# A state-space stage with its dt series in one run, its gate ahead of the convolution taps, square sums on column groups, and a feed-forward block begun inside the last gate

## The chip, the cores and the metric

One Trainium2 chip, one core of it. The time is the device time of one execution in microseconds, given as the median of several runs; a profiled execution gives the trace. TensorE does the matmuls, VectorE and ScalarE work on SBUF and PSUM, GpSimd does small powers.

## The reference

32 sequences of 32 tokens with 256 channels, float32, go through two blocks of cross attention, a mixer and a feed-forward layer each. The change lies in the second block's last two layers:

```python
xn = layernorm(x) * ln_w + ln_b
z, xBC, dt = split(xn @ in_proj_w.T, [512, 512 + 768])
xBC = silu(causal_depthwise_conv(xBC, conv_w, 4 taps) + conv_b)
xs, B, C = split(xBC, [512, 640])
dt = softplus(dt + dt_bias)                 # 8 heads
h = h * exp(dt * A) + dt * xs * B;  y = h @ C     # scan over the 32 tokens
y = (y + D * xs) * silu(z)
y = y * rsqrt(mean(y * y) + eps) * norm_w
x = x + y @ out_proj_w.T
x = x + (silu(x @ wg.T) * (x @ wu.T)) @ wd.T      # after a layer norm; hidden size 768
```

## The kernel before

Each engine has its own program, written out by hand in the order in which it runs; a step waits on the counters of the others (`wait_ge`), and the table `ORDER` names the steps of each engine. The order within an engine is thus fixed, and an instruction that waits holds up all behind it.

The 1024 tokens are 8 tiles of 128. The state-space stage takes them in two rounds of 4 tiles (512 tokens, `r` = 0 and 1). Instead of a step-by-step scan, a round computes the decays between tokens of a sequence as exp of a cumulative-sum matmul and multiplies a masked score matrix:

- TensorE: `scan_bc_dt` (chunks xbc4 and xbc5, which are B and C, with the small dt matmuls between), `scan_xbc` (chunks 0 to 3 of xs), `scan_cum` (needs X), `scan_z`, `scan_scores` (B times C on tiles of 32 columns), `scan_rows` (16 transposes of xs, L1893), `scan_y` (128 matmuls on 32-row tiles), `scan_project` (y times the output weights) and `scan_square`. A chunk is two matmuls 128x512; each float32 matmul has two records in the trace. All matmuls have line L1489, the transposes of the norm L1502.
- ScalarE: `conv_input` copies a chunk into a padded buffer (L868) and makes the last tap (L869); `dt_exp` (L883); the decays (L893); silu of conv and gate (L874, L878); `skip` (D times xs, L908); `squares` (L913).
- VectorE: three more taps per chunk (`tap`, L1359); softplus of dt as a polynomial: dt_raw L1364, abs and max L1367 and L1368, dt_2e L1370, ..., dt_p15 L1378, then `series`, 7 dependent steps (L1382), dt L1396, dtA L1399, and X L1408, which is dtA spread against a triangle; `scan_states` (L1418 to L1425); `scan_gate` (L1434, L1440) adds y and the skip and multiplies by silu(z), which makes ya and yz; `scan_mean_square` L1445; `scan_out` L1451 adds the result to x. Layer-norm statistics and normalisation of round 1 (L1248 to L1260) stand within round 0.

In both rounds the seven `series` steps alternate with taps, one each. In round 1 the gate of round 0 follows dtA. TensorE puts the output of round 0 between chunks 2 and 3 of round 1; round 1's output comes after its own gate, with the square sums (four matmuls with a single moving column of ones, accumulated over 4 chunks, for each of 4 tiles) between projections.

The feed-forward block takes pairs of tiles, p = 0 to 3: norm, four transposes to bank 6, evacuation (L699), 12 matmuls 128x256 into gate banks 0 to 2 and 12 into up banks 3 to 5, silu (L926), product (L1474), 12 matmuls down into bank 7, residual (L1478). It starts after round 1's last residual `x3`; all four pairs run through `ffn_tensor`, `ffn_scalar` and `ffn_vector`, the first three in a loop, and pair p + 1's norm runs within pair p.

Of the kernel before, what the change touches and what calls it, by code (L numbers as in the profile page):

```python
# [107 lines left out]
        xr0 xr1 xr2 xr3 tap0_4 tap1_4 tap2_4 dt_raw dt_abs dt_pos dt_2e dt_r dt_s dt_s2 dt_p15 tap0_5 dt_p13 tap1_5  # L108
        dt_p11 tap2_5 dt_p9 tap0_0 dt_p7 tap1_0 dt_p5 tap2_0 dt_p3 tap0_1 dt_p1 tap1_1 dt tap2_1 dtA X tap0_2 tap0_3
        tap1_2 tap1_3 tap2_2 tap2_3""",  # L110
    "scan_out_tensor": """
        G xs0 xs1 xs2 xs3 y out0 sq0 out1""",
    "scan_out_scalar": """
        xD0 xD1 xD2 xD3 square0 square1""",
# [107 lines left out]
def perceiver_kernel(nc, I, out):  # L222
# [4 lines left out]
    with ctx:  # L227
# [142 lines left out]
        def out_bank(r, i):  # L370
            return bank[i][:, 0:D] if r else bank[4 + i // 2][:, (i % 2) * D:(i % 2 + 1) * D]
# [317 lines left out]
        def _(act):  # L689
# [167 lines left out]
            def scan_in_scalar(r):  # L857
# [52 lines left out]
            def squares(r):  # L910
                for i in range(2):
# [9 lines left out]
            act.sem_inc(AT5.sem, AT5.round())  # L921

            def ffn_scalar(p, nxt):
                for n in range(3):
                    act.wait_ge(*PE5.after(f"g{n}", p))
                    nc.scalar.activation(sg5[:, 2 * n:2 * n + 2, :], view(bank[n], "p (c t) -> p c t", c=2), ACT.Silu, scale=1.0 / 127.0)\  # L926
                        .then_inc(AC5.done(f"silu{n}"), 1)
# [3 lines left out]
            xnT_evac(PT5, AT5, xnT5, bank[6], "xnT", "tr", 0)  # L931
            with act.Fori(0, NPAIR - 1) as p:
                ffn_scalar(p, p + 1)
# [4 lines left out]
        def _(dve):  # L938
# [423 lines left out]
            def step_widths(r):  # L1362
# [5 lines left out]
                nc.vector.tensor_scalar_max(dts["m"], dts["d"], 0.0).then_inc(VI4.done("dt_pos"), 1)  # L1368
                dve.wait_ge(*AI4.after("dt_exp", r))
# [15 lines left out]
            def scan_in_vector(r):  # L1385
                for k in range(3):
                    tap(r, k, 4)
                step_widths(r)
                if r == 0:
                    scan_stats(1)  # L1390
                for i, (k, c) in enumerate(((0, 5), (1, 5), (2, 5), (0, 0), (1, 0), (2, 0), (0, 1))):
                    tap(r, k, c)
                    series(r, 13 - 2 * i)
                tap(r, 1, 1)
                dve.wait_ge(*VI4.after("dt_p1", r))
                nc.vector.scalar_tensor_tensor(dt4[r], dts["p"], 2.0, dts["m"], ALU.mult, ALU.add).then_inc(VI4.done("dt"), 1)  # L1396
                tap(r, 2, 1)
# [3 lines left out]
                if r == 0:  # L1401
                    scan_norm(1)
# [634 lines left out]
```

## Time and profile before

| | |
|---|---|
| median of 3 runs | 729.96 us (728.36 to 734.89) |
| profiled execution | 725.66 us, its span 723.9 us |
| busy in the span | TensorE 632.6 us (87%), VectorE 334.7, ScalarE 223.3, GpSimd 53.8 |
| chain that ended last | TensorE 69%, issue 11%, VectorE 9%, ScalarE 6% |
| state-space stage, 536 to 652 us | TensorE busy 91.3 of 116 us, VectorE 61.1, ScalarE 44.4, mean granted clock 0.86 |
| feed-forward block, 652 to 724 us | TensorE busy 67.7 of 72 us, mean granted clock 0.95 |

The busy shares are averages over many stages. The stage at hand is read from its own timeline: which engine an idle stretch of TensorE waits for, and what that engine did in the meantime. The granted clock is the share of 2.4 GHz that TensorE was allowed: 0.50 is 1.2 GHz.

### The profile page before, as it was taken

The page shows a single profiled execution, that of the slowest core. Times are in us where ns is not written, and L with a number is a line of the kernel's source. Part 1 is how long each engine was busy: PE and PEld are TensorE (multiplying, and loading weights), DVE is VectorE, ACT ScalarE, POOL GpSimd, SP SyncE. Part 2 cuts the span into 40 slices and gives each one's busy share as a digit, 9 for nine tenths or more (in the row PEclk, how much of TensorE's full clock was granted, in tenths as well). Part 3 has the DMA queues.
Part 4 walks back from the last instruction along what each step waited for, and adds up shares of the span by engine and source line. Part 5 has one row for each costly group of instructions (what it writes and reads, how often), then busy time and mean ns, then how long its engine had stood idle before and what let it go on. Part 6 is the DMA issues. An engine that isn't in the chain of part 4 may idle for free.

```text
span 723.9 us, 11678 instructions
## 1 busy us (share of the span) xinstructions
PE 632.6 (87%) x3896; PEld 460.8 (64%) x3896; DVE 334.7 (46%) x912; ACT 223.3 (31%) x509; POOL 53.8 (7%) x72
## 2 busy tenths in 40 slices
PE   4687877899899999699999999999996977779998
PEld 2355444455699888558658757865863546467886
DVE  2457566444321112428527716825948463632221
ACT  1162534614111111124334334323324641611110
POOL 1001010002100001400000000200101000000000
PEclk9999989879999999999999999999998898967999
DMA  9916199910268992270610430330000000000000
GB/s 270 320 36 185 42 343 367 261 39 30 87 211 301 305 345 79 66 234 2 176 44 0 125 93 0 109 109 1 0 1 1 0 2 1 2 1 2 14 14 29
DMA packets 54015, 76.86 MB, mean 106 GB/s; under 512 B 5429, under 2 KB 42646, under 8 KB 53982
## 3 DMA queue, kind: packets, MB, share of 16 engines
q1 hardware_dynamic: 52446, 72.23, 32.1%
q0 software_dynamic: 1536, 4.20, 1.7%
q8 instruction: 19, 0.31, 0.2%
q14 instruction: 14, 0.11, 0.1%
HBM read 68.26 MB, written 8.16 MB: 106 GB/s over the span
## 4 chain that ended last, share of the span: by engine, by line
PE 69%; issue 11%; DVE 9%; ACT 6%; DMA 2%; POOL 2%; SPq 0%; POOLq 0%; DVEq 0%; ACTq 0%
PE ps L1489 62%; PE ps L1794 2%; DMA big<-expert_in 2%; DVE big L1359 2%; PE ps L1502 2%; PE ps L1811 2%; POOL big L640 1%; ACT L759 1%; DVE big L450 1%; ACT big L744 1%; DVE big L1293 1%; PE ps L1689 1%; ACT L717 1%; DVE big L1315 1%; ACT big L759 1%
## 5 line engine op out<-in xcount | busy, mean ns | idle before, releaser
L1489 PE MATMUL ps<-big 128*128 128x256 f32 (+13 forms) x3432 | 586.6, 349 | 46.8 <-DVE big L1440 10.0
L1489 PEld LDWEIGHTS ps<-big 128*128 128x128 f32 (+6 forms) x3432 | 406.8, 173 | 192.1 <-issue 92.1
L835 ACT ACTIVATE big<-ps,big 128x257 f32<-128x257 f32 x64 | 30.4, 476 | 73.7 <-DVE big L1298 43.7
L1502 PE MATMUL ps<-big 128*128 128x128 f32 x80 | 16.6, 354 | 29.9 <-DVE big L450 20.8
L1192 DVE TENSOR_TENSOR big<-big,ps 128x512 f32<-128x512 f32 x16 | 11.0, 688 | 68.0 <-ACT big L801 68.0
L459 POOL TENSOR_TENSOR big<-big 128x2 f32<-128x2 f32 x20 | 14.3, 716 | 326.6 <-DVE big L443 326.4
L1293 DVE TENSOR_REDUCE big<-ps 128x1 f32<-128x257 f32 x64 | 27.1, 423 | 20.7 <-PE ps L1489 20.7
L1359 DVE SCALAR_TENSOR_TENSOR big<-big 128x512 f32<-128x512 f32 x36 | 26.2, 748 | 20.5 <-ACT big L869 20.4
L699 ACT COPY big<-ps 128x512 f32<-128x512 f32 x20 | 11.7, 585 | 75.6 <-PE ps L1502 75.6
L1502 PEld LDWEIGHTS ps<-big 128*128 128x128 f32 x80 | 11.6, 175 | 36.5 <-DVE big L450 17.3
L1273 DVE TENSOR_SCALAR big<-ps 64x256 f32<-64x256 f32 x32 | 13.3, 417 | 38.9 <-ACT big L828 38.9
L1307 DVE SCALAR_TENSOR_TENSOR big<-big,ps 128x192 f32<-128x192 f32 x64 | 26.5, 414 | 4.5 <-PE ps L1489 3.8
L1315 DVE COPY big<-ps 128x256 f32<-128x256 f32 x64 | 26.8, 418 | 1.0 <-PE ps L1811 1.0
L1794 PE MATMUL ps<-big 128*128 128x128 f32 x128 | 25.2, 277 | 1.5 <-DVE big L1300 1.5
L797 ACT COPY big<-ps 128x256 f32<-128x256 f32 x16 | 6.0, 372 | 66.2 <-PE ps L1689 66.2
L1811 PE MATMUL ps<-big 128*128 128x128 f32 x128 | 24.6, 273 | 1.4 <-DVE big L1307 1.4
L839 ACT COPY big<-ps 128x256 f32<-128x256 f32 x64 | 23.3, 364 | 4.3 <-PE ps L1794 4.0
L1300 DVE TENSOR_SCALAR big<-big 128x257 f32<-128x257 f32 x64 | 22.9, 357 | 2.3
L1794 PEld LDWEIGHTS ps<-big 128*128 128x128 f32 x128 | 16.7, 140 | 10.0 <-DVE big L1300 4.7
L926 ACT ACTIVATE big<-ps 128x512 f32<-128x512 f32 x12 | 7.2, 597 | 46.9 <-PE ps L1489 46.9
L1474 DVE TENSOR_TENSOR big<-big,ps 128x512 f32<-128x512 f32 x12 | 8.2, 687 | 28.8 <-PE ps L1489 28.8
L450 DVE TENSOR_SCALAR big<-big 128x256 f32 (+1 forms) x40 | 16.3, 450 | 10.0 <-POOL big L459 9.7
(168 smaller groups left out, 441.3 us busy)
## 6 DMA issues: line engine op xcount, KB each, us to landing
big<-in_e_gu SPq DMA_DIRECT2D x16, 1024.0 KB, 7.5
big<-in_ctx_N SPq DMA_DIRECT2D x16, 768.0 KB
big<-in_ctx_T SPq DMA_DIRECT2D x16, 514.0 KB
big<-in_e_dn SPq DMA_DIRECT2D x16, 512.0 KB, 8.8
big<-in_ctx_T SPq DMA_DIRECT2D x16, 257.0 KB
big<-in_ctx_last SPq DMA_DIRECT2D x8, 384.0 KB
expert_in<-big SPq DMA_DIRECT2D x1, 2944.0 KB, 19.2
big<-expert_in SPq DMA_DIRECT2D x16, 128.0 KB, 6.4
```

Of the source, the lines that this page charges most:

```text
L450: nc.vector.tensor_scalar(dst(j), src(j), mv[:, j, 0:1], rstd[:, j:j + 1], ALU.subtract, ALU.mult).then_inc(V.done(f"{tag}_norm{j}"), 1)
L835: nc.scalar.activation(pr3[s % 4], bank[s % 2][:, 0:KEYS], ACT.Exp, bias=nmx3[:, s % 4:s % 4 + 1], accum_out=sm3[:, s % 4:s % 4 + 1]).then ...
L839: nc.scalar.copy(view(pT3[s % 2], "p a b -> p (a b)"), bank[2 + s % 2][:, 0:2 * P])\
L1293: nc.vector.reduce_max(nmx3[:, s % 4:s % 4 + 1], bank[s % 2][:, 0:KEYS], AX, negate=True)\
L1300: nc.vector.tensor_scalar_mul(pr3[u % 4], pr3[u % 4], rs3[:, u % 4:u % 4 + 1]).then_inc(VE3.done(f"norm{u}"), 1)
L1307: nc.vector.scalar_tensor_tensor(op3[u % 2][:, 0:DC], cLb[b // BT][:, b % BT, :], pr3[u % 4][:, KEYS - 1:KEYS], bank[4 + u % 2][:, 0:DC], ...
L1315: nc.vector.tensor_copy(oT3[:, b // BT, :, 4 * g:4 * g + 4, b % BT * S:(b % BT + 1) * S], view(bank[6 + u % 2][:, 0:2 * P], "p (c h s) -> ...
L1359: nc.vector.scalar_tensor_tensor(acc, xp[:, c, :, k:k + S], m_conv[:, c, k:k + 1], acc, ALU.mult, ALU.add)\
L1489: return nc.tensor.matmul(o, l, r, start=first, stop=last)
L1502: last = nc.tensor.transpose(bk[:, k * PW + j * P:k * PW + (j + 1) * P], rows[j][:, k * P:(k + 1) * P], ident)
L1794: last = nc.tensor.transpose(bank[2 + u % 2][:, c * P:(c + 1) * P], pr3[u % 4][:, c * P:(c + 1) * P], ident)
L1811: last = nc.tensor.transpose(bank[6 + u % 2][:, c * P:(c + 1) * P], op3[u % 2][:, c * P:(c + 1) * P], ident)
```

## The change

It moves instructions in three engines' programs and replaces the square sums. The diff, cut to its core (ScalarE, VectorE, TensorE; the `ORDER` table follows the same order):

```diff
-            return bank[i][:, 0:D] if r else bank[4 + i // 2][:, (i % 2) * D:(i % 2 + 1) * D]
+            return bank[(0 if r else 4) + i // 2][:, (i % 2) * D:(i % 2 + 1) * D]
...
-                for c in range(3):
+                for c in range(4):
                     conv_input(c)
                 if r:
                     squares(r - 1)
-                conv_input(3)
-                if r:
                     act.wait_ge(*PO4.after("y", r - 1))
...
             def squares(r):
+                square(r)
+                act.wait_ge(*PO4.after("sq", r))
+                nc.scalar.copy(sq4[:, 0, :], bank[6]).then_inc(AO4.done("sq_evac"), 1)
...
-            skip(NQUAD - 1)
-            squares(NQUAD - 1)
...
+            xnT_evac(PT5, AT5, xnT5, bank[0], "xnT", "tr", 0)
+            skip(NQUAD - 1)
+            ffn_silu(0, 0, 2)
+            squares(NQUAD - 1)
+            ffn_silu(0, 1, 4)
+            ffn_silu(0, 2, 2)
+            xnT_evac(PT5, AT5, xnT5, bank[6], "xnT", "tr", 1)
+            with act.Fori(1, NPAIR - 1) as p:
                 ffn_scalar(p, p + 1)
...
                 nc.vector.tensor_scalar_max(dts["m"], dts["d"], 0.0).then_inc(VI4.done("dt_pos"), 1)
+                tap(r, 1, 4)
+                tap(r, 2, 4)
                 dve.wait_ge(*AI4.after("dt_exp", r))
...
-                for k in range(3):
-                    tap(r, k, 4)
+                tap(r, 0, 4)
                 step_widths(r)
-                if r == 0:
-                    scan_stats(1)
-                for i, (k, c) in enumerate(((0, 5), (1, 5), (2, 5), (0, 0), (1, 0), (2, 0), (0, 1))):
-                    tap(r, k, c)
-                    series(r, 13 - 2 * i)
-                tap(r, 1, 1)
+                for i in range(13, 0, -2):
+                    series(r, i)
...
                 for k in range(TAPS - 1):
+                    tap(r, k, 5)
+                if r == 0:
+                    scan_stats(1)
+                for k in range(TAPS - 1):
+                    tap(r, k, 0)
+                    tap(r, k, 1)
+                if r == 0:
+                    scan_norm(1)
+                for k in range(TAPS - 1):
+                    if r and k == TAPS - 2:
+                        scan_mean_square(0)
                     tap(r, k, 2)
                     tap(r, k, 3)
...
-            norm_ffn(0)
+            norm_stats(dve, VN5, "ln", 0, tiles_of(0), 1e-5)
             scan_states(1)
+            norm_apply(dve, VN5, GN5, "ln", 0, tiles_of(0), lambda j: xn5[j])
             scan_gate(1)
...
+            ffn_hidden(0, 0, 2, 3)
+            scan_mean_square(1)
+            scan_out(1)
+            dve.wait_ge(*VO4.after("x3", 1))
+            norm_ffn(1)
+            ffn_hidden(0, 1, 4, 5)
+            ffn_hidden(0, 2, 2, 3)
+            ffn_out(0)
...
                 for c in range(4):
-                    last = mm(bank[6][:, j:j + 1], sq4[:, c, j * P:(j + 1) * P], K["ones"][:, 0:1], c == 0, c == 3)
-                if j == 3:
-                    last.then_inc(PO4.done("sq0"), 1)
+                    last = mm(bank[6][c * S:(c + 1) * S, :], K["ones"][:, 0:S], sq4[:, c, :])
+                last.then_inc(PO4.done("sq"), 1)
+
+            def scan_total(r):
+                pe.wait_ge(*AO4.after("sq_evac", r))
+                for j in range(4):
+                    last = mm(bank[7][:, j:j + 1], sq4[:, 0, j * P:(j + 1) * P], K["ones"][:, 0:1])
+                last.then_inc(PO4.done("total"), 1)
...
+            def scan_output(r):
+                pe.wait_ge(*VO4.after("yz1", r))
+                scan_project(r, 0)
+                scan_square(r)
+                scan_project(r, 1)
+                scan_project(r, 2)
+                scan_total(r)
+                scan_project(r, 3)
...
             scan_rows(1)
+            transpose_norm(VN5, PT5, bank[0], xn5, "tr", "ln", 0)
             scan_y(1)
...
+            pe.wait_ge(*AT5.after("xnT", 0))
+            ffn_up(0, 0, 2, 3)
+            scan_output(1)
+            ffn_up(0, 1, 4, 5)
+            pe.wait_ge(*VE5.after("h0", 0))
+            ffn_up(0, 2, 2, 3)
+            transpose_norm(VN5, PT5, bank[6], xn5, "tr", "ln", 1)
+            pe.wait_ge(*VO4.after("mean_square", 1))
+            ffn_down(0)
```

`ffn_silu`, `ffn_hidden`, `ffn_out`, `ffn_up` and `ffn_down` are the bodies of the former per-pair functions, with the banks as arguments. The square sums are now: `ones` with 32 columns against each squared chunk, into 32 partitions of bank 6 for each chunk; an evacuation to SBUF (`sq_evac`); and one matmul per tile that adds the 128 partitions, so the mean is divided by 32 more. Chunk xbc3 of round 1 stands ahead of the output of round 0.

VectorE in round 0 before, from dt_p15 (L1378) over the statistics to the first pairs of tap (L1359) and series step (L1382), of which there are seven:

```order
L1378 TENSOR_SCALAR big<-big 128x32
L1248 BN_STATS big<-big 128x6 x4
L1251 BN_AGGR big<-big 128x2 x4
L1253 TENSOR_SCALAR big<-big 128x4
L1254 TENSOR_SCALAR big<-big 128x4
L1359 SCALAR_TENSOR_TENSOR big<-big 128x512
L1382 SCALAR_TENSOR_TENSOR big<-big 128x32
```

The same place now, with series (L1393), dt (L1402), dtA (L1404), X (L1411) and then taps (L1368):

```order
L1389 TENSOR_SCALAR big<-big 128x32
L1393 SCALAR_TENSOR_TENSOR big<-big 128x32 x7
L1402 SCALAR_TENSOR_TENSOR big<-big 128x32
L1404 TENSOR_TENSOR big<-big 128x32
L1411 TENSOR_TENSOR big<-big 128x1024
L1368 SCALAR_TENSOR_TENSOR big<-big 128x512 x3
```

Seven taps, the statistics and the normalisation moved from ahead of X to behind it.

TensorE in round 1 before, from `scan_y(0)` to `scan_y(1)`: six matmuls of chunks 0 to 2, the output of round 0, the rest:

```order
L1489 MATMUL ps<-big 64x32 x128
L1489 MATMUL ps<-big 128x512 x6
L1489 MATMUL ps<-big 128x256 x8
L1489 MATMUL ps<-big 128x1 x16
L1489 MATMUL ps<-big 128x256 x8
L1489 MATMUL ps<-big 128x512 x12
L1489 MATMUL ps<-big 32x32 x16
L1893 MATMUL ps<-big 128x128 x16
L1489 MATMUL ps<-big 64x32 x128
```

And now:

```order
L1514 MATMUL ps<-big 64x32 x128
L1514 MATMUL ps<-big 128x512 x8
L1514 MATMUL ps<-big 128x256 x4
L1514 MATMUL ps<-big 32x512 x4
L1514 MATMUL ps<-big 128x256 x8
L1514 MATMUL ps<-big 128x1 x4
L1514 MATMUL ps<-big 128x256 x4
L1514 MATMUL ps<-big 128x512 x10
L1514 MATMUL ps<-big 32x32 x16
L1918 MATMUL ps<-big 128x128 x16
L1527 MATMUL ps<-big 128x128 x4
L1514 MATMUL ps<-big 64x32 x128
```

Two matmuls of chunk 3 moved ahead of the output, 16 one-column matmuls became four 32x512 and four one-column ones, and the norm's transposes (L1527) stand between `scan_rows` and `scan_y`.

TensorE after `scan_y(1)` now: the first eight of these are feed-forward matmuls, and the 20 are the last projection group and sixteen more of the feed-forward block:

```order
L1514 MATMUL ps<-big 128x256 x12
L1514 MATMUL ps<-big 32x512 x4
L1514 MATMUL ps<-big 128x256 x8
L1514 MATMUL ps<-big 128x1 x4
L1514 MATMUL ps<-big 128x256 x20
L1527 MATMUL ps<-big 128x128 x4
L1514 MATMUL ps<-big 128x256 x12
```

## Rows read from the trace of the kernel before

**Rows 1.** TensorE's largest waits, 536 to 724 us: line, releaser, total us, times, longest.

```profile
PE ps L1489 <- DVE big L1440: 10.0, 2, 7.2
PE ps L1489 <- DVE big L1408: 7.0, 1, 7.0
PE ps L1489 <- issue: 2.0, 1, 2.0
```

**Rows 2.** Timeline of round 0: start us, us, engine, line, operation, count, [idle before].

```profile
548.43 0.18 DVE L1370 TENSOR_SCALAR big<-big 128x32 f32<-128x32 f32 x1 [0.21 <-ACT big L883]
...
549.59 1.40 DVE L1248 BATCH_NORM_STATS2 big<-big 128x6 f32<-128x256 f32 x4
...
559.76 1.21 DVE L1408 TENSOR_TENSOR big<-big 128x1024 f32<-128x1024 f32 x1
```

**Rows 3.** Timeline of round 0, from X on.

```profile
560.89 4.05 DVE L1359 SCALAR_TENSOR_TENSOR big<-big 128x512 f32<-128x512 f32 x6
...
561.03 12.68 PE L1489 MATMUL ps<-big 128*128 128x512 f32 x52 [7.02 <-DVE big L1408]
...
573.24 0.35 PEld L1489 LDWEIGHTS ps<-big 128*32 128x32 f32 x32 [0.76 <-ACT big L878]
...
573.85 1.05 ACT L874 ACTIVATE big<-big 128x1024 f32<-128x1024 f32 x1
...
574.95 1.97 PE L1893 MATMUL ps<-big 128*128 128x128 f32 x16
```

**Rows 4.** VectorE's groups by shape, 545 to 566: count, busy us, mean ns, idle before.

```profile
L1359 DVE SCALAR_TENSOR_TENSOR big<-big 128x512 f32<-128x512 f32 x18 | 13.1, 747 | 2.5 <-ACT big L869 2.4
...
L1382 DVE SCALAR_TENSOR_TENSOR big<-big 128x32 f32<-128x32 f32 x7 | 1.3, 185 | 0.0
```

**Rows 5.** Stretches after pauses: window, its length, busy us by engine; granted clock is third-last.

```profile
561.00:567.00 6.00, 5.97 (x7) 2.53 (x8) 3.95 (x6) 0.60 (x1) 0.00 (x0) 0.50 0.00 0
601.33:604.70 3.37, 3.37 (x8) 2.75 (x9) 1.74 (x2) 1.03 (x1) 0.00 (x0) 0.50 0.00 0
653.72:659.30 5.58, 5.58 (x13) 4.46 (x14) 1.44 (x6) 0.60 (x1) 0.69 (x1) 0.50 0.01 1
```

**Rows 6.** Timeline of round 1, to the gate.

```profile
584.58 0.18 DVE L1370 TENSOR_SCALAR big<-big 128x32 f32<-128x32 f32 x1 [1.33 <-ACT big L883]
...
594.11 0.59 ACT L868 COPY big<-ps 128x512 f32<-128x512 f32 x1 [0.45 <-PE ps L1489]
...
596.14 1.28 DVE L1434 TENSOR_TENSOR big<-big,ps 128x512 f32<-128x512 f32 x2
```

**Rows 7.** Timeline of round 1, from output of round 0 to last silu.

```profile
601.33 23.52 PE L1489 MATMUL ps<-big 128*128 128x256 f32 x120 [7.25 <-DVE big L1440]
...
615.53 0.60 ACT L868 COPY big<-ps 128x512 f32<-128x512 f32 x1 [13.16 <-PE ps L1489]
...
618.96 0.60 ACT L893 ACTIVATE big<-ps 128x512 f32<-128x512 f32 x1 [1.68 <-PE ps L1489]
...
624.98 1.05 ACT L874 ACTIVATE big<-big 128x1024 f32<-128x1024 f32 x1
```

**Rows 8.** Timeline of the last gate and output.

```profile
629.87 2.94 PE L1489 MATMUL ps<-big 32*64 32x32 f32 x256 [1.76 <-DVE big L1425]
...
635.52 14.36 PE L1489 MATMUL ps<-big 128*128 128x256 f32 x64 [2.71 <-DVE big L1440]
...
648.85 0.16 DVE L1445 TENSOR_SCALAR big<-ps 128x4 f32<-128x4 f32 x1 [10.86 <-PE ps L1489]
...
653.01 0.59 ACT L699 COPY big<-ps 128x512 f32<-128x512 f32 x1 [13.93 <-PE ps L1502]
```

**Rows 9.** TensorE's one-column matmuls, 635 to 650.

```profile
L1489 PE MATMUL ps<-big 128*128 128x1 f32 x32 | 4.7, 269 | 0.0
```

**Rows 10.** Timeline: the first feed-forward residual.

```profile
672.97 0.69 DVE L1478 SCALAR_TENSOR_TENSOR big<-ps,big 128x512 f32 x1 [5.08 <-PE ps L1489]
```

**Rows 11.** Chain that ended last: one steady pair of the feed-forward block.

```profile
683.63 15.60 PE ps L1489 x72
```

More of the change, by code:

```diff
@@ L1443, in scan_mean_square @@
             def scan_mean_square(r):
[L1444 to L1445 removed]
+                dve.wait_ge(*PO4.after("total", r))
+                nc.vector.tensor_scalar(ssq, bank[7][:, 0:4], 1.0 / (S * DIN), 1e-5, ALU.mult, ALU.add).then_inc(VO4.done("mean_square"), 1)
             def scan_out(r):
@@ L1921, in scan_in_tensor @@
             def scan_in_tensor(r, between):
-                for c in range(3):
+                for c in range(4):
                     scan_xbc(r, c)
                 between()
-                scan_xbc(r, 3)
                 scan_cum(r, 0)
@@ L1931, in scan_in_tensor, with ffn_up, ffn_down @@
                 scan_scores(r)
-            def first_round_out():
-                pe.wait_ge(*VO4.after("yz1", 0))
-                scan_project(0, 0)
-                scan_project(0, 1)
-                for j in range(4):
-                    scan_square(0, j)
-                scan_project(0, 2)
-                scan_project(0, 3)
+            def scan_output(r):
[6 more added lines that the diff above has]
+                scan_project(r, 3)
+            def ffn_up(p, n, g, u):
+                for w, o, tag in ((f_g, g, "g"), (f_u, u, "u")):
+                    for c in (2 * n, 2 * n + 1):
+                        for k in range(2):
+                            last = mm(bank[o][:, (c % 2) * PW:(c % 2 + 1) * PW], w[:, k, c * P:(c + 1) * P], xnT5[:, k, :], k == 0, k == 1)
+                    last.then_inc(PE5.done(f"{tag}{n}"), 1)
+            def ffn_down(p):
+                for j in range(2):
+                    for c in range(6):
+                        if c % 2 == 0:
+                            pe.wait_ge(*VE5.after(f"h{c // 2}", p))
+                        last = mm(bank[7][:, j * D:(j + 1) * D], h5[:, c, j * P:(j + 1) * P], f_d[:, c, :], c == 0, c == 5)
+                last.then_inc(PE5.done("down"), 1)
             scan_bc_dt(0)
@@ L1968, in ffn_tensor @@
                     pe.wait_ge(*VE5.after(f"h{n}", p - 1))
-                    for w, o, tag in ((f_g, 0, "g"), (f_u, 3, "u")):
-                        for c in (2 * n, 2 * n + 1):
-                            for k in range(2):
-                                last = mm(bank[o + n][:, (c % 2) * PW:(c % 2 + 1) * PW], w[:, k, c * P:(c + 1) * P], xnT5[:, k, :], k == 0, k == 1)
-                        last.then_inc(PE5.done(f"{tag}{n}"), 1)
+                    ffn_up(p, n, n, 3 + n)
                 if nxt is not None:
@@ L1976, in ffn_tensor @@
                 pe.wait_ge(*VE5.after("x", p - 1))
-                for j in range(2):
-                    for c in range(6):
-                        if c % 2 == 0:
-                            pe.wait_ge(*VE5.after(f"h{c // 2}", p))
-                        last = mm(bank[7][:, j * D:(j + 1) * D], h5[:, c, j * P:(j + 1) * P], f_d[:, c, :], c == 0, c == 5)
-                last.then_inc(PE5.done("down"), 1)
-            transpose_norm(VN5, PT5, bank[6], xn5, "tr", "ln", 0)
-            with pe.Fori(0, NPAIR - 1) as p:
+                ffn_down(p)
+            with pe.Fori(1, NPAIR - 1) as p:
                 ffn_tensor(p, p + 1)
```

67 lines of the change are left out of this document (27 added, 40 removed).

## The prediction

> **What bounds the kernel now.** I read the waits of TensorE first. From 536 us, the end of the second attention block, to the end of the span, its three largest releasers are two places where VectorE is late, and one pause with no releaser [rows 1]. Then the timeline of the state-space stage says which VectorE work is late. In round 0 TensorE ends chunk xbc3 at 554.0 and stands 7.02 us for X, the product that the cumulative-sum matmul needs; X begins at 559.76 [rows 2, 3], because seven of its steps alternate with convolution taps. In round 1 it stands 7.25 us for the gated y, which queues behind the same alternation; the gate begins at 596.14 [rows 6, 7]. In the last gate it stands 2.71 us more, then does output and square sums to 648.85, and the feed-forward block can't start before the residual is in x: its first operand is evacuated at 653.01 [rows 8]. Last the clock: after each such pause TensorE resumes at 1.2 GHz (granted 0.50): 6.0 us after the first, 3.37 after the second, 5.58 at the start of the feed-forward block [rows 5]. So the stage is a chain of TensorE and VectorE in turns, and each TensorE pause is paid for twice.
>
> **Prices.** At full clock 36 matmuls of 256 columns take 15.60 us, 0.433 each [rows 11]; one of 512 columns is twice that, 0.866. A tap is 0.747 us, in a run of six 4.05, so 0.675 each when the next doesn't depend on it; a series step is 0.185 [rows 3, 4], and step by step in a dependent chain about 0.22 (five such steps, one of them a longer reciprocal, lie between 548.43 and 549.6 [rows 2]). Of the 14.2 us between 601.33 and 615.53 [rows 7], 16 projections are 6.9 and two 512-column matmuls 1.7; 3.37 us at half clock lost 1.7 [rows 5]; that leaves 3.9 for the 16 one-column square matmuls, 0.24 each. [Rows 9] has their records (two for each matmul, mean 269 ns, overlapping), which bounds it from above.
>
> **Part 1, the series in one go, round 0.** Two taps now stand before the step at 548.43, which moves to 549.3. Five steps of the chain take 1.15, seven series steps 1.55, dt and dtA 0.45: X runs 552.5 to 553.7, just ahead of TensorE's 554.0. The 7.02 us pause goes. What is late next is VectorE: after X it still has three dependent taps (2.3), statistics of the next tokens (1.9, as from 549.59 to the next step before), six taps (4.1), the normalisation (1.35) and six taps (4.05), so it ends at 567.4, where before it ended at 564.94 [rows 3]. ScalarE's last silu, 573.85 before [rows 3], then starts at 567.4. **Gain 6.4.** A wrong 0.3 us here costs 0.3.
>
> The gain has a price. TensorE runs through its matmuls by 563.2 and has only eight transposes until 568.5, so its clock should be low there, as after the 7 us pause, and the 16 transposes (1.97) and the next projections (5.5: from 576.9 to 582.4 before, being four 0.866 and eight small pairs) start at 1.2 GHz. Between nothing (if the scores and transposes in the gap keep the clock up) and 5 us (1.9 for the transposes at half rate, 3 for 6 us as in [rows 5]) I take **4.0**, near the upper end, since the pause is near the one of 7 us. Round 1's dt is then ready at 580.1 and not 582.4: 2.3 earlier.
>
> **Part 2, gate ahead of the taps, xbc3 ahead of the output, round 1.** The exponential ended before 584.58 [rows 6] and now before 582.3; chain, series and dtA (3.3) bring the gate to 585.6, ten earlier than 596.14. Its 5.1 us (596.14 to 601.3) end at 590.8. TensorE comes after that: y 2.9, the 2.0 us pause without a releaser (it may move or go; I keep it), four chunks 6.9, and 0.8 for a stretch at low clock (half of the 1.7 that [rows 5] lost at 601.33): 592.7. So the 7.25 us pause goes too, and TensorE is the late one. ScalarE evacuates xbc3 (1.3) and then squares y (two of 1.06): 596.1. TensorE has one projection group (1.7) for that time and stands 1.7. That wait is new, because ScalarE's squares now queue behind xbc3's evacuation.
>
> **Part 3, the square sums.** 16 one-column matmuls (3.9) become four with 32 columns of ones, 512 moving, and after an evacuation four one-column ones (1.0). The four go to different column groups. One after another they take 3.5; side by side 0.9. The nearest row is the scores: 16 matmuls on the same column groups, two records each, loaded in 0.35 us [rows 3], so 11 ns per record, where 32 columns at the 427 ns of 512 would be 27: 2.4 times faster. I take **1.5**. The evacuation (0.6) lies beside two projection groups (3.5). The Trainium skill has the same ratio: in "TensorE: Matmul & The Clock Gate", Part 3, it gives three 32-column tiles of 512 columns a speedup of 2.38; by it the estimate is 1.5 as well. It also has a rule against the change: in "TensorEngine Tiling (Array Packing)", Key Properties, a change of tiling mode drains the array. No row shows such a drain by itself; an estimate from a record's 590 ns against its 427 ns spacing would be 0.2 us for each of eight switches at most, 1.3 us in all.
>
> Output of round 0: squares done 597.6, three projection groups 5.2, totals 1.0, and 0.8 for a low clock after the new wait: 604.6. There the cumulative sum starts, at 615.5 before [rows 7]: **10.9 earlier**, 8.6 more than at dt. VectorE's own line is no hindrance: X at 592, fifteen taps to 603.5, while the last silu needs them at 613. From decay to last silu the order is as before (618.96 to 624.98 [rows 7]), so 10.9 holds.
>
> **Part 4, the feed-forward block inside the last gate.** Added ahead of y: the normalisation of the first pair is put behind the four products, 0.75, and four transposes, of which the last two follow it, 0.35. TensorE waits there for VectorE, and y (2.94 from 629.87 [rows 8]) queues behind: 1.1 later. VectorE doesn't have to wait, and ScalarE's evacuation and skip products (0.6 + 0.65 to the first) lie beside y. For a lower clock in y I add 0.5, between nothing and 2. y ends at 632.8 - 10.9 + 1.6 = 623.5.
>
> From y's end to the first feed-forward result at 672.97 [rows 10] before: 40.2 us. After: eight matmuls (3.5) run beside the gate's 5.1; at low clock for the first 5 us, as in [rows 5], they take 5.8, so the clock takes the cover and 0.7. Then one group 1.7, squares 1.5, two groups 3.5, totals 1.0, one group 1.7, sixteen matmuls 6.9, four transposes 0.6, down projection 5.2: 27.9, and 0.1 to VectorE. Mean square, GpSimd and residual (649 to 651.9 before, in the open) lie beside the sixteen matmuls: the residual is in x 3 us after the last group, and down doesn't need the second pair's norm. What went: 2.7 of pause, 3.9 around the residual and the evacuation, 1.4 of squares, and 4 of the 6.6 lost at 1.2 GHz. **Gain 12.2.** The remaining three pairs have the same instructions.
>
> **Sum.** 2.3 + 8.6 - 1.6 + 12.2 = 21.5 us. On the profiled execution (725.66 us, span 723.9) this gives 704.2. The median of the runs is 729.96, 4.3 above it; the same gain from the median gives **708 us**. About 1%, 7 us, is what a measurement can tell from no change here.
>
> **The rivals.** *The forecast, 0.5*: 704 to 712. *The clock holds, 0.2*: the 4.0 in round 0 and most of the 2.8 later aren't lost, perhaps the 2.0 us pause goes; speaks for it that eight transposes and scores lie in the gap, against it [rows 5]. 21.5 + 4.0 + 2.0 = 27.5: 702. *Column groups one after another and low clock in more places, 0.18*: each square sum 2 us more, and two further stretches like 3.37 us at half (1.7 each): 21.5 - 7.4 = 14: 716. The row of the scores speaks against the first half: there 32 moving columns are so short that it says little of 512. *The waits only move, 0.08*: TensorE gets behind the new queues (projection behind ScalarE's squares, y behind the norm) by another 4 us each, and a second pause like that of 2.0 us comes up in the straight code added for the first pair: 21.5 - 10 = 11.5: 718. *Slower, 0.04*: with small tiles, transposes and the new waits between, TensorE stays at 1.2 GHz from 563 on through the first pair. It has some 62 us of full-clock work there, and each us of it at half rate costs one more; I have counted about 7 of them. The sign turns when 21.5 more are run so, a third of it; if all 55 are, the time is 708.5 + 55 = 763. Against: every stretch of 6 us of dense matmuls has ended at full clock before [rows 5].
>
> **The numbers.** Faster by over 1% (below 722.7): the first three cases and most of the fourth, 0.94. Within 1%: 0.03. Slower: 0.03. The range runs from 700 (the second case, with the column groups side by side: 1.2 less) to 718 (the fourth case); outside lie half of the fourth case, the fifth, and the tips of the second and third, 0.15 together.
>
> **What would show it.** In the changed profile: no wait of TensorE on X over 1 us; the last silu of round 0 near 567 to 568; VectorE, not TensorE, the later one there; granted clock 0.5 on the transposes after it; the gate of round 1 finished before TensorE gets to it; the four matmuls on 32 columns done in 1.5 us; a wait on ScalarE's square of some 1.7 us; y of round 1 about 1 us behind the last product; eight 256-column matmuls during the last gate; first feed-forward residual near 651. The prediction is wrong if the square sums take over 3 us, if the clock stays low over more than 10 us of dense work, or if the first pair's transposes hold y back by more than 2 us.

## The result, and the profile after

The changed kernel takes 705.72 us (median of 4 runs, 704.65 to 706.87), the kernel before 729.6 (4 runs): the ratio is 0.9684, 95% interval 0.9642 to 0.9725, 3.2% less. 23.9 us were gained, 21.5 were forecast; 708 was said, with 700 to 718.

The profiled execution has a span of 705.2 us. That is only 18.7 less than the 723.9 of before, because the state-space stage began 4.0 us later in it: before the first matmul the chain that ended last has an issue stretch of 26.1 us where the trace of before has 23.1, and the rest lies in stages that the change doesn't touch. So stage by stage I count from the first evacuation of a chunk (line L868: ScalarE copies it out of PSUM), 544.11 before and 548.10 after. From there to the first feed-forward residual it is 128.9 us before and 106.0 now, 22.9 less. The waits of TensorE from 536 us on, that answer to [rows 1] (line, releaser, total us, times, longest):

```profile
PE ps L1918 <- ACT big L874: 4.5, 2, 3.2
PE ps L1514 <- issue: 2.5, 2, 1.7
PE ps L1514 <- ACT big L916: 1.6, 1, 1.6
PE ps L1527 <- DVE big L450: 1.6, 1, 1.6
...
PE ps L1514 <- DVE big L1454: 0.4, 1, 0.4
```

The 7.0 us for X is gone and of the 10.0 for the gate 0.4 is left. New are 3.2 us for ScalarE's last silu, 1.6 for its squares (L916) and 1.6 for the norm (L450). The timeline of round 0, for [rows 2, 3]:

```profile
556.25 1.23 DVE L1411 TENSOR_TENSOR big<-big 128x1024 f32<-128x1024 f32 x1
...
570.85 1.06 ACT L874 ACTIVATE big<-big 128x1024 f32<-128x1024 f32 x1 [3.24 <-DVE big L1368]
...
571.97 3.25 PE L1918 MATMUL ps<-big 128*128 128x128 f32 x14 [3.20 <-ACT big L874]
```

X began at 556.25, 8.15 us after the first evacuation (552.26 in the time of [rows 2], against 559.76), and TensorE ran straight through. VectorE's taps came last, the silu waited for them and TensorE for the silu. Round 1, for [rows 6, 7]:

```profile
582.03 0.19 DVE L1373 TENSOR_TENSOR big<-ps,big 128x32 f32<-128x32 f32 x1 [0.83 <-PE ps L1514]
...
585.29 12.88 PE L1514 MATMUL ps<-big 32*64 32x32 f32 x130 [1.66 <-issue]
...
587.73 1.28 DVE L1448 TENSOR_TENSOR big<-big,ps 128x512 f32<-128x512 f32 x2
...
596.47 0.60 ACT L868 COPY big<-ps 128x512 f32<-128x512 f32 x1 [0.45 <-PE ps L1514]
...
597.63 2.00 ACT L916 ACTIVATE big<-big 128x1024 f32<-128x1024 f32 x2
...
599.78 12.51 PE L1514 MATMUL ps<-big 128*32 128x512 f32 x52 [1.61 <-ACT big L916]
...
600.90 0.59 ACT L911 COPY big<-ps 128x512 f32<-128x512 f32 x1 [1.27 <-PE ps L1514]
605.33 0.16 DVE L1459 TENSOR_SCALAR big<-ps 128x4 f32<-128x4 f32 x1 [2.47 <-PE ps L1514]
...
608.09 0.60 ACT L891 ACTIVATE big<-ps 128x512 f32<-128x512 f32 x1 [6.60 <-PE ps L1514]
```

The gate (L1448) was done before the four chunks were, so TensorE went from chunk 3 to projection, and stood 1.61 us for ScalarE's squares. The four 32x512 matmuls took from 599.78 to 600.9. The y matmuls had the pause without a releaser again, 1.66 us. The last gate and the feed-forward block, for [rows 8, 10]:

```profile
616.63 1.05 ACT L874 ACTIVATE big<-big 128x1024 f32<-128x1024 f32 x1
...
620.89 0.73 DVE L450 TENSOR_SCALAR big<-big 128x256 f32<-128x256 f32 x2
...
621.35 0.76 PE L1527 MATMUL ps<-big 128*128 128x128 f32 x4 [1.59 <-DVE big L450]
...
625.01 6.72 PE L1514 MATMUL ps<-big 32*64 32x32 f32 x131 [0.85 <-issue]
...
626.96 1.28 DVE L1448 TENSOR_TENSOR big<-big,ps 128x512 f32<-128x512 f32 x2 [5.34 <-PE ps L1514]
...
632.16 16.22 PE L1514 MATMUL ps<-big 128*128 128x256 f32 x80 [0.42 <-DVE big L1454]
...
635.22 0.59 ACT L911 COPY big<-ps 128x512 f32<-128x512 f32 x1 [2.02 <-PE ps L1514]
639.64 0.16 DVE L1459 TENSOR_SCALAR big<-ps 128x4 f32<-128x4 f32 x1 [6.94 <-PE ps L1514]
...
654.05 0.69 DVE L1488 SCALAR_TENSOR_TENSOR big<-ps,big 128x512 f32<-128x512 f32 x1 [4.88 <-PE ps L1514]
```

The norm (L450) and its transposes (L1527) stand ahead of y; y was done at 626.9; the eight feed-forward matmuls ended 0.42 us before the gate did, and the first feed-forward residual (L1488) began at 654.05, where before it was 672.97. Last the clock, for [rows 5] (window, length, busy us and count by engine; the granted clock is the third from the end):

```profile
572.00:578.00 6.00, 6.00 (x23) 4.97 (x24) 4.70 (x9) 3.70 (x6) 0.00 (x0) 0.50 0.00 0
585.30:591.50 6.20, 6.20 (x112) 3.55 (x112) 5.72 (x17) 0.69 (x2) 0.00 (x0) 0.50 0.01 3
622.50:629.00 6.50, 5.64 (x230) 5.11 (x228) 1.94 (x3) 2.69 (x5) 0.00 (x0) 0.50 0.02 5
```

Three stretches at 1.2 GHz, one behind each of the silu wait, the pause in y of round 0, and the norm wait. The same instants in all kernels, us from the first chunk evacuation, read off the timelines. Here rows(0) is the start of round 0's row transposes, dt(r) VectorE's first step on dt, gate(r) its first step on round r's gate (so gate(0) lies within round 1), and cum(1) the first decay (L893 before), right behind the cumulative sum:

| kernel | rows(0) | dt(1) | gate(0) | cum(1) | gate(1) | first residual |
|---|---|---|---|---|---|---|
| before | 30.8 | 38.6 | 52.0 | 72.6 | 88.7 | 128.9 |
| after | 23.9 | 33.9 | 39.6 | 60.0 | 78.9 | 106.0 |
| e1_series | 23.9 | 33.5 | 39.2 | 58.0 | 74.3 | 114.3 |
| e2_squares | 29.2 | 37.0 | 50.5 | 70.4 | 89.0 | 126.0 |
| e3_no_early_ffn | 23.9 | 33.5 | 39.2 | 57.0 | 75.2 | 112.0 |
| e4_one_column | 23.9 | 33.6 | 39.3 | 62.4 | 81.3 | 111.2 |
| e5_fill | 23.9 | 31.0 | 36.7 | 52.4 | 71.6 | 98.7 |
| e6_xbc3_back | 23.9 | 33.9 | 39.6 | 60.6 | 79.2 | 106.3 |
| e7_two_groups | 23.9 | 32.5 | 38.2 | 56.4 | 75.9 | 103.0 |
| e8_fill_and_groups | 23.9 | 31.0 | 36.7 | 52.1 | 68.9 | 97.8 |
| e9_tiny_fill | 23.9 | 33.9 | 39.6 | 55.2 | 73.9 | 101.1 |
| e10_before_fill | 27.8 | 35.6 | 45.6 | 67.8 | 86.6 | 125.7 |

Identical code differs by up to 1.6 us between these traces (rows(0) of before and of e2_squares, dt(1) of e7_two_groups and of the changed kernel), where the clock rises at another instant, and by 3.0 us at cum(1), where the changed kernel's trace has a low clock behind the pause in y and that of e3_no_early_ffn not: the pause is there (1.81 us), the clock stays at 1.00 behind it.

The 22.9 us can be split. From the first evacuation to the first residual, TensorE's idle time is the length less its busy time; what low clock cost is its busy time times the missing share of the clock, added up over stretches of half a microsecond; the rest is work at full clock:

| kernel | length | idle | lost at low clock | the rest |
|---|---|---|---|---|
| before | 128.9 | 25.4 | 14.1 | 89.4 |
| e1_series | 114.3 | 14.9 | 10.1 | 89.3 |
| after | 106.0 | 11.2 | 9.2 | 85.6 |
| e9_tiny_fill | 101.1 | 8.4 | 5.9 | 86.8 |
| e5_fill | 98.7 | 6.6 | 2.7 | 89.4 |

So the change took out some 14 us of idle time, 5 of low clock and 4 of work, which is the square sums. These are single executions: the clock's share is as uncertain as the 3 us above.

### The profile page after: what moved, and what is told of

Same layout as the page of the kernel before. It is cut to its first block, busy times and chain, and to the rows that moved or that the text cites. A ratio compares the mean times of both kernels' runs of the same rounds, so it can differ in the third digit from the quotient of the medians.

```text
span 705.2 us, 11578 instructions
## 1 busy us (share of the span) xinstructions
PE 625.9 (89%) x3864; PEld 454.3 (64%) x3864; DVE 336.6 (48%) x912; ACT 224.4 (32%) x511; POOL 55.1 (8%) x72
## 4 chain that ended last, share of the span: by engine, by line
PE 75%; DVE 7%; issue 7%; ACT 7%; POOL 2%; DMA 1%; POOLq 0%; DVEq 0%; SPq 0%; ACTq 0%
PE ps L1514 68%; PE ps L1819 2%; PE ps L1527 2%; PE ps L1836 2%; POOL big L640 1%; ACT L759 1%; DVE big L450 1%; ACT big L744 1%; PE ps L1918 1%; ACT big L874 1%; DVE big L1302 1%; DVE big L1368 1%; PE ps L1714 1%; ACT L717 1%; DVE big L1324 1%
## 5 line engine op out<-in xcount | busy, mean ns | idle before, releaser
L1514 PE MATMUL ps<-big 128*128 128x256 f32 (+12 forms) x3400 | 578.3, 356 | 30.9 <-ACT big L705 3.7
L1514 PEld LDWEIGHTS ps<-big 128*128 128x128 f32 (+6 forms) x3400 | 398.9, 178 | 176.2 <-issue 95.8
L1527 PE MATMUL ps<-big 128*128 128x128 f32 x80 | 16.6, 352 | 30.8 <-DVE big L450 23.0
L1201 DVE TENSOR_TENSOR big<-big,ps 128x512 f32<-128x512 f32 x16 | 11.0, 689 | 67.4 <-ACT big L801 67.4
L1302 DVE TENSOR_REDUCE big<-ps 128x1 f32<-128x257 f32 x64 | 27.1, 424 | 20.7 <-PE ps L1514 20.7
L1527 PEld LDWEIGHTS ps<-big 128*128 128x128 f32 x80 | 11.4, 172 | 37.1 <-DVE big L450 19.1
L699 ACT COPY big<-ps 128x512 f32<-128x512 f32 x20 | 11.7, 586 | 67.7 <-PE ps L1527 67.6
L1282 DVE TENSOR_SCALAR big<-ps 64x256 f32<-64x256 f32 x32 | 13.3, 417 | 38.8 <-ACT big L828 38.8
L1368 DVE SCALAR_TENSOR_TENSOR big<-big 128x512 f32<-128x512 f32 x36 | 25.2, 748 | 5.2 <-ACT big L869 4.9
L1309 DVE TENSOR_SCALAR big<-big 128x257 f32<-128x257 f32 x64 | 22.9, 358 | 2.3
L450 DVE TENSOR_SCALAR big<-big 128x256 f32 (+1 forms) x40 | 16.3, 450 | 9.9 <-POOL big L459 9.5
L1331 DVE TENSOR_TENSOR big<-ps,big 128x256 f32<-128x256 f32 x8 | 3.4, 426 | 35.5 <-PE ps L1514 35.5
```

Source lines behind the costliest of these rows:

```text
L450: nc.vector.tensor_scalar(dst(j), src(j), mv[:, j, 0:1], rstd[:, j:j + 1], ALU.subtract, ALU.mult).then_inc(V.done(f"{tag}_norm{j}"), 1)
L1302: nc.vector.reduce_max(nmx3[:, s % 4:s % 4 + 1], bank[s % 2][:, 0:KEYS], AX, negate=True)\
L1309: nc.vector.tensor_scalar_mul(pr3[u % 4], pr3[u % 4], rs3[:, u % 4:u % 4 + 1]).then_inc(VE3.done(f"norm{u}"), 1)
L1368: nc.vector.scalar_tensor_tensor(acc, xp[:, c, :, k:k + S], m_conv[:, c, k:k + 1], acc, ALU.mult, ALU.add)\
L1514: return nc.tensor.matmul(o, l, r, start=first, stop=last)
L1527: last = nc.tensor.transpose(bk[:, k * PW + j * P:k * PW + (j + 1) * P], rows[j][:, k * P:(k + 1) * P], ident)
```

## The experiments

My theory was that the gain adds up from the forecast's pieces: waits of TensorE that go, the starts at low clock behind them, and shorter square sums. The main rival was that the pieces overlap, so that one of them carries the rest. The experiments ran later and on three chips, and the changed kernel was not run beside them; the kernel before was, with medians of 729.09 (e1 to e4), 728.15 (e5 to e8) and 728.79 (e9, e10), against 729.6. Differences to the changed kernel's 705.72 are uncertain by that much, and the instants above serve as a second reading.

**e1_series: VectorE's new order alone.**

```diff
--- before
-                for i, (k, c) in enumerate(((0, 5), (1, 5), (2, 5), (0, 0), (1, 0), (2, 0), (0, 1))):
-                    tap(r, k, c)
-                    series(r, 13 - 2 * i)
+                for i in range(13, 0, -2):
+                    series(r, i)
...
+                    tap(r, k, 5)
```

> The kernel before with VectorE's new order alone (the dt series in one run, taps behind X, in round 1 behind the gate); output, square sums and feed-forward block as before. Theory (each TensorE pause goes, and with it a start at low clock): as in the changed kernel up to round 1's cumulative sum, which comes 12 us earlier than before, because here the squares are ready in time and there a wait of 1.6 us and the moved chunk stand in the way; from there on as before. 12 us less than before, 717.5. Rival (the pauses are only filled by what is late next, and the gain of round 1 needs the shorter square sums and the moved chunk): 6 us less, 723.5.

716.76 us against 729.09, ratio 0.9836 (0.978 to 0.9891), 12.3 less. Its own trace:

```profile
591.87 21.84 PE L1492 MATMUL ps<-big 128*128 128x256 f32 x120 [1.05 <-DVE big L1443]
592.01 2.01 ACT L913 ACTIVATE big<-big 128x1024 f32<-128x1024 f32 x2
...
604.40 0.59 ACT L868 COPY big<-ps 128x512 f32<-128x512 f32 x1 [10.37 <-PE ps L1492]
```

TensorE stood 1.05 us ahead of round 0's output and didn't stand for the squares, which were done beside two projection groups. Its cumulative sum came at 58.0, two ahead of the changed kernel's 60.0; but the clock also stayed up behind its pause in y, where the changed kernel lost 3.2, so these two can't be put down to the squares alone. So half of the whole gain needs neither the new square sums nor the moved chunk.

**e2_squares: the square sums alone**, in the kernel before, with ScalarE's evacuation behind its squares.

```diff
--- before
-                for j in range(4):
-                    scan_square(0, j)
+                scan_square(0)
                 scan_project(0, 2)
+                scan_total(0)
```

> The kernel before with the square sums by column groups alone, in about the old places. Theory (column groups run side by side, 1.1 us for the four, and the totals take 1.0): 1.8 us less in each round, and up to 1.4 more if the clock doesn't fall during round 1's output: 3.6 to 5 us less than before, 725. Rival (they run one after another, 3.5 us, and the evacuation is waited for): no change, 729.5 to 730.5.

728.03 us, ratio 0.9992 (0.9954 to 1.0029): no change that can be told. Its profiled execution has the first residual 2.9 earlier. Between the gate and the cumulative sum of round 0 it has 19.9 us where before has 20.5: 0.7 less, not 1.8, with 2.5 us lost at low clock around that output where before lost 1.7. In round 1 the mean square came 13.3 after the gate and not 16.0, but round 1's y had a pause too, of 1.7, which the trace of before lacks. The interval still allows 3 us less, so the theory was too high, and the rival isn't shown either; e4 decides whether the four run side by side.

**e4_one_column: the square sums in one column group**, in the changed kernel.

```diff
--- after
-                    last = mm(bank[6][c * S:(c + 1) * S, :], K["ones"][:, 0:S], sq4[:, c, :])
+                    last = mm(bank[6][0:S, :], K["ones"][:, 0:S], sq4[:, c, :], c == 0, c == 3)
```

> The changed kernel with all four square sums accumulated in the same column group, 32 partitions of one bank, so that they can't run side by side. Theory (side by side they take 1.1 us): one after another 3.5, 2.4 us more in each of the two rounds, nothing hides it: 4.8 slower than the changed kernel, 710.5. Rival (the four don't overlap in the changed kernel either, or something else covers them): 0 to 1 us, 706.

710.29 us, 4.6 above the changed kernel's median of the first runs. The evacuation (L911) shows why:

```profile
601.59 6.61 PE L1514 MATMUL ps<-big 128*32 128x512 f32 x21 [1.61 <-ACT big L916]
...
605.23 0.58 ACT L911 COPY big<-ps 32x512 f32<-32x512 f32 x1 [3.78 <-PE ps L1514]
```

ScalarE waited 3.78 us for the four matmuls where it waited 1.27 in the changed kernel, 2.5 more; in round 1 the same. The first residual came 5.2 later. So the four run side by side in the changed kernel: about 1.1 us against 3.6. The comparison is with four matmuls in one group, a form that neither kernel has: with the totals (1.0) it is 4.6 a round, more than the 3.9 of the old one-column sums, where side by side it is 2.1.

**e3_no_early_ffn: the feed-forward block begun as before.**

```diff
--- after
             scan_rows(1)
-            transpose_norm(VN5, PT5, bank[0], xn5, "tr", "ln", 0)
             scan_y(1)
-            pe.wait_ge(*AT5.after("xnT", 0))
-            ffn_up(0, 0, 2, 3)
             scan_output(1)
```

> The changed kernel with the feed-forward block started after the last residual, as before; parts 1 to 3 stay. Theory (the early start fills the gate, the residual's chain and the evacuation, and keeps the clock): y ends 1 to 3 us earlier, since no norm stands ahead of it, and from there to the first feed-forward residual it takes 37 us where the changed kernel takes 27: 8 us slower than the changed kernel, 714. Rival (most of this gain is from the square sums and the clock, which stay): 4 us slower, 710.

714.1 us, ratio to before 0.9787 (0.9731 to 0.9844), 8.4 above the changed kernel.

```profile
630.80 10.91 PE L1504 MATMUL ps<-big 128*128 128x256 f32 x48 [5.24 <-DVE big L1450]
...
642.91 0.66 PE L1517 MATMUL ps<-big 128*128 128x128 f32 x4 [1.20 <-DVE big L1461]
643.60 0.59 ACT L699 COPY big<-ps 128x512 f32<-128x512 f32 x1 [7.53 <-PE ps L1517]
```

From the gate to the first residual 36.9 us, in the changed kernel 27.1: TensorE stood 5.24 us for the gate, 1.2 for the residual and 0.75 for the evacuation (L699). The norm ahead of y is gone, and the gate began 8.5 us behind the row transposes where it is 9.1 in the changed kernel. The early start is worth about 8 us of the 24 by the medians, as expected; this trace has the first residual only 6.1 later than the changed kernel's, having lost nothing at low clock behind round 0's pause in y, where that one lost 3.2.

**e6_xbc3_back: chunk 3 behind the output again.**

```diff
--- after
-                for c in range(4):
+                for c in range(3):
                     scan_xbc(r, c)
                 between()
+                scan_xbc(r, 3)
```

> The changed kernel with round 1's chunk xbc3 behind the output of round 0 again, on TensorE and on ScalarE. Theory (TensorE has the same work between the gate and the cumulative sum, and the wait for ScalarE's squares stays 1.6 us, since both move): the same time, 705 to 706.5. Rival (the chunk covers part of that wait): 1.5 us slower, 707.

705.07 us (702.14 to 706.21): the same. The wait for the squares is 1.6 in both. Moving the chunk brought nothing by itself.

**e7_two_groups: two projection groups ahead of the square sums.**

```diff
--- after
                 scan_project(r, 0)
-                scan_square(r)
                 scan_project(r, 1)
+                scan_square(r)
                 scan_project(r, 2)
```

> The changed kernel with two projection groups ahead of the square sums and not one, in both rounds. Theory (the 1.6 us wait for ScalarE's squares is what puts the cumulative sum of round 1 later than in the kernel that has only VectorE's new order, 59.99 against 58.05 us from the stage's first evacuation): that wait goes, 1.6 us less, 704. Rival (the totals then wait for the evacuation, or the clock moves elsewhere): 0 to 0.5, 705.5.

701.83 us (700.31 to 706.63), 3.9 less than the changed kernel, of which the trace explains 2.9:

```profile
598.39 2.00 ACT L916 ACTIVATE big<-big 128x1024 f32<-128x1024 f32 x2
...
601.72 0.59 ACT L911 COPY big<-ps 128x512 f32<-128x512 f32 x1 [1.33 <-PE ps L1514]
604.40 0.16 DVE L1459 TENSOR_SCALAR big<-ps 128x4 f32<-128x4 f32 x1 [0.26 <-PE ps L1514]
```

No wait on ScalarE's squares is left, and the totals don't wait either. 1.6 us are this; another 1.4 were there at dt(1) already, in the same code, from a shorter low stretch. (A shorter low stretch behind a longer pause in round 0's y gave 0.6 more, and a longer pause in round 1's y took 0.7 back.) So the wait was the price of putting only one group beside the squares. The runs alone wouldn't show it: 700.31 to 706.63 overlaps the changed kernel's 704.65 to 706.87.

**e5_fill: work for TensorE in the 3.2 us gap.**

```diff
--- after
                 scan_transpose(1, k)
+            for k in range(4):
+                mm(bank[2], ident, m_in[:, k % 2, 0:QW])
             scan_rows(0)
```

> The changed kernel with four 512-column matmuls on constant weights, whose result nobody reads, put ahead of round 0's 16 row transposes, where TensorE waits 3.2 us for VectorE's taps. They are extra work of 3.5 us. Theory (the price of the gap is the start at 1.2 GHz behind it, 3.0 us in the changed kernel's trace): granted clock 1.00 through the transposes and the next projections, the transposes 0.3 later, round 1's dt 2.7 earlier; 2 to 2.7 us less than the changed kernel, 703.3. Rival (the clock falls all the same, or the pause in y then falls into a low stretch at another place): no gain, 705.7 to 706.5.

696.56 us (695.93 to 701.97), 9.2 less, over three times what was expected; in the trace the first residual comes 7.2 earlier. Its granted clock behind the gap, and through y of round 0:

```profile
569.00:575.50 6.50, 6.50 (x37) 4.60 (x37) 5.13 (x10) 4.92 (x8) 0.00 (x0) 1.00 0.01 3
577.00:583.00 6.00, 6.00 (x183) 3.63 (x171) 4.98 (x18) 3.37 (x6) 0.00 (x0) 1.00 0.03 5
```

dt(1) came 2.9 earlier: that's the 3.0 us that the changed kernel loses at 1.2 GHz. But 4.7 more were gained from dt(1) to the cumulative sum: the pause of 1.66 us in the y matmuls wasn't there, nor the low stretch behind it, which cost 3.2 (585.3 to 591.5 above and a little on either side). Did the full clock take the pause away, or the four instructions?

**e9_tiny_fill: the same four instructions, one column each.**

```diff
--- e5_fill
-                mm(bank[2], ident, m_in[:, k % 2, 0:QW])
+                mm(bank[2][:, 0:1], ident, m_in[:, k % 2, 0:1])
```

> The changed kernel with four matmuls in the same place as in e5_fill, but of one column each: the same added instructions in the program, next to no TensorE activity in the 3.2 us gap. In e5_fill the 7.2 us from the first evacuation to the first feed-forward residual were 3.0 and 3.2 us of starts at 1.2 GHz and a 1.7 us pause without a releaser in the y matmuls. Theory (activity in the gap holds the clock; the pause has another cause, the place of the code): the clock is 0.50 behind the gap as in the changed kernel, and the time is that of the changed kernel less at most the pause, 704 to 706. Rival (the place of the code is what counts): as e5_fill, 697.

699.19 us (698.08 to 701.62), between both expectations.

```profile
569.60:575.60 6.00, 6.00 (x23) 4.96 (x24) 4.67 (x9) 3.66 (x6) 0.00 (x0) 0.50 0.00 0
576.00:584.00 8.00, 8.00 (x279) 5.77 (x278) 4.32 (x14) 4.05 (x6) 0.00 (x0) 1.00 0.02 4
```

The clock is 0.50 behind the gap as in the changed kernel, and dt(1) comes at the same 33.9. But y of round 0 has no pause, the clock stays up behind it, and the cumulative sum comes 4.8 earlier. So the two are separate: activity in the gap is worth 2.9 us, and four more instructions ahead of y take its pause away, which with the low clock behind it is worth 4.8 against this trace. The pause is 1.6 to 2.4 us in round 0's y in all eight traces without added instructions, and is missing in all four with them (e10_before_fill below is the fourth). What low clock it brings varies: nothing in the traces of e1_series and e3_no_early_ffn, 1.7 us in those of before and e7_two_groups, 3.2 in the changed kernel's.

What the pause is was not tried. In the kernel before, DMA engines of the core move data in the microsecond where it begins, and are idle in the next. The DMA view of 575 to 592 us names two packets, 0.03 MB, both of the queue for instructions. That fits TensorE waiting for instructions, but is only argued: in e9_tiny_fill such a transfer falls into the middle of the same y, and nothing stops. The last line is that one:

```profile
583.00:584.00 1.00, 0.69 (x69) 1.00 0.08 16
584.00:585.00 1.00, 0.00 (x0) 1.00 0.00 0
...
581.50:582.00 0.50, 0.50 (x71) 0.50 (x58) 0.03 (x1) 0.49 (x2) 0.00 (x0) 1.00 0.14 33
```

The pause partly moved: e5_fill has one of 1.5 us in y of round 1, where the changed kernel's is 0.85, and e8_fill_and_groups one of 1.8 in the feed-forward matmuls inside the gate, where the gate covers most of it.

**e8_fill_and_groups: both, and two filling matmuls behind round 1's row transposes.**

```diff
--- e5_fill with e7_two_groups
             scan_rows(1)
+            for k in range(2):
+                mm(bank[2], ident, m_in[:, k, 0:QW])
             transpose_norm(VN5, PT5, bank[0], xn5, "tr", "ln", 0)
```

> The changed kernel with both: four filling matmuls ahead of round 0's row transposes, two projection groups ahead of the square sums, and two filling matmuls (1.7 us, result unread) behind round 1's row transposes, where TensorE waits 1.6 us for the norm. Theory (low clock and waits add up): 2.5 + 1.6 + 0.5 less than the changed kernel, 701. Rival (what one gives the other takes, since y and the gate then set the end): 2.5 less, 703.

694.68 us (692.97 to 695.15), ratio to the kernel before 0.9521 (0.9472 to 0.957): the fastest version, 11 us below the changed kernel's median, 8.2 at the first residual of the traces. Beside e5_fill it has only 1.9 more. The two groups brought nothing there at the cumulative sum (52.1 against 52.4): with TensorE early, it waits for the gate, and the squares are ready right behind that. y of round 1 had full clock and no pause, and the gate began 2.8 earlier; the feed-forward matmuls inside the gate then took the pause, and 0.9 was left at the end.

**e10_before_fill: work in the pauses of the kernel before.**

```diff
--- before
+            def fill(r):
+                pe.wait_ge(*AI4.after("tap3_1", r))
+                for k in range(7):
+                    mm(bank[2], ident, m_in[:, k % 2, 0:QW])
```

> The kernel before with seven 512-column matmuls on constant weights, result unread, in each of its two long TensorE pauses (7.0 us ahead of the cumulative sum of round 0, 7.25 us ahead of the output of round 0): the waits stay, their activity doesn't. Theory (each pause is paid for twice): granted clock 1.00 behind both, the 3.1 us and 1.7 us lost there go, and perhaps the 1.7 us at 587 to 591: 5 to 6.5 us less than before, 723 to 724 where before has 729. Rival (the low clock there lies beside ScalarE's or VectorE's work and costs nothing): 0 to 1 us.

724.25 us, ratio 0.9921 (0.9883 to 0.9958), 4.5 less, between theory and rival. But this isn't the price of the two pauses' low clock alone: the added instructions also took away the pause in round 0's y (2.05 us before) and the low stretch behind it (1.7), and the gate of round 0 came 6.4 earlier, 3.4 of it from there. The profiled execution is the slowest of the ten (728.32). In it round 0's rows came 3.1 earlier (27.8 against 30.8), which is just the 3.1 us of [rows 5]'s first stretch. The second had a surprise:

```profile
562.00:568.00 6.00, 4.99 (x12) 1.99 (x11) 6.00 (x14) 0.03 (x1) 0.00 (x0) 1.00 0.00 1
596.00:602.00 6.00, 4.14 (x13) 2.15 (x12) 5.79 (x8) 2.11 (x2) 0.00 (x0) 1.00 0.00 0
603.00:607.00 4.00, 4.00 (x32) 3.83 (x31) 0.00 (x0) 0.00 (x0) 0.00 (x0) 0.98 0.00 0
607.00:614.00 7.00, 7.00 (x22) 5.96 (x23) 0.00 (x0) 0.00 (x0) 0.00 (x0) 0.53 0.00 0
```

These are stretches of the two pauses (562 and 596), then the one-column square matmuls (603 to 607, TensorE busy all the time), all at or near full clock, and then seven us at 0.53, in the projections and the chunk behind them. So the second pause's low stretch, 1.7 us lost before, came back at a place where TensorE had nothing to wait for, and cost 3.4; the gain at the first residual was 3.2 in this trace.

## Why the prediction was right

Right in sign and size, and in nearly every step; two terms were mis-sized.

- Part 1: X at 552.3 in the old time base (552.5 said), no wait on it, the silu at 566.9 (567.4). Right.
- The low clock behind the gap: 4.0 was charged, 3.0 measured (6.0 us at 0.50). The row transposes also began 7.0 earlier (6.4 said), and from them to dt the new order needs 7.1 us at full clock (e5_fill) where before took 7.8. So dt(1) was 4.7 earlier instead of 2.3.
- Part 2: gate(0) 12.4 earlier (10.5 said), the fourth chunk evacuated from 592.5 in the old base (592.7), the wait for ScalarE's squares 1.6 (1.7). Here two errors met: 0.8 was charged for low clock behind the pause in y, 3.2 was lost there. This is the term that was most wrong, and no single figure could be right: traces of the same code lost 3.2 and nothing (e3_no_early_ffn) there, and the kernel before 1.7, at 587 to 591 us, which [rows 5] left out.
- Part 3: 1.5 said for the four matmuls, 1.1 measured. The speedup is 3.6/1.1, about 3.3. The Trainium skill's figure of 2.38 for three column tiles ("TensorE: Matmul & The Clock Gate", Part 3) had given the same 1.5; it is for three tiles, and the measured one for four lies above it. Of the drain at a change of tiling mode, which the Trainium skill also states ("TensorEngine Tiling (Array Packing)", Key Properties), nothing shows: the mean square of round 0 began at 605.3, where 599.8 and the sum without a drain (1.1, two projection groups 3.5, totals 1.0) give 605.4. The cumulative sum was 12.6 earlier (10.9 said).
- Part 4: the norm ahead of y 1.6 us of wait and 0.76 of transposes. Gate(1) 9.9 earlier (9.3 said): y took 4.9 us rather than 3.4, with a pause of 0.85 and the clock at 0.50. From y's end to the first residual 27.1 (28.0 said, 40.2 before); the eight matmuls just fitted under the gate.
- The sum: 22.9 in the traces, 21.5 said. Its four terms were 2.3, 8.6, -1.6 and 12.2; the traces give 4.7, 7.9, -2.7 and 13.0. That the sum is off by only 1.4 is in part luck, since two terms came out above and two below. The step from there to the median, the same gain from the median of before, held: 729.6 - 22.9 = 706.7.
- The sign of being wrong that came nearest is the clock's: it was low over 18 us of work in all, but in three stretches of at most 6.4 us, not in one of over 10.

The rivals: that the clock holds did not happen by itself, but e5_fill shows that it pays when it is made to. That the column groups run one after another is refuted by e4_one_column. The new waits are there, at 1.6 and 1.6, not 4 more each.

By the experiments VectorE's order is worth 12 us and the early feed-forward block 8. That leaves 3 to 4 for the new square sums, which fits the 4 us less work in the table and 1.8 a round from the traces (3.9 against 1.1 and 1.0); alone in the old kernel they gained nothing that can be told. Forced into one column group they would cost 5 more. The moved chunk is worth nothing. Filling the gap in round 0 shows its low clock to be worth 2.9 more.

## What to carry to other kernels

When an engine waits for a chain of tiny dependent steps, run the chain by itself and put the filler behind its consumer, then read which engine is last next: here it was the same one, and TensorE's 7.0 us wait became one of 3.2. Price each TensorE pause twice, the wait and the start at 1.2 GHz behind it, with a range, for here the second price was 0, 1.7 and 3.2 us behind pauses of 1.6 to 2.4; where the wait must stay, a few unread matmuls in it gave back 3 us. Added instructions can also shift a pause further on, so put in the same number of tiny ones as a control before giving the gain to what they do. Before moving work ahead of a queue, look for what else would fit beside the new wait: one projection group more would have covered the squares.

## What the runs showed that was not expected

- Four more instructions in TensorE's program, with next to no work, gained 6.5 us (699.19 against 705.72, not run side by side; 4.9 at the first residual of the traces): the 1.7 us pause in the y matmuls of round 0 went, and 3.2 us of low clock with it, while the one in round 1's y grew from 0.85 to 1.2.
- The clock fell while TensorE was fully busy, in or behind a run of one-column matmuls: at 645.9 in the kernel before (0.50 to 659), at 634.5 in e1_series (to 648.5) and at 607 in e10_before_fill (0.53 for 7 us). The same matmuls in the other round of these three kernels brought no fall, so what decides it stays open. The changed kernel's outputs, with 32x512 matmuls in their place, ran at 1.00 in both rounds.
- Four matmuls of 512 columns on four column groups: 1.1 us, in one group 3.6.
